# A new order for the prologue and layer 0 of a two-layer kernel: rank biases, x3, copies, matrices and the first down tile

## The chip, the cores and the metric

The kernel runs on one NeuronCore of one Trainium2 chip. The metric is the device time of one execution in microseconds (us), as the median of several runs. The engines are PE (TensorE, matrix products), ACT (ScalarE), DVE (VectorE), POOL (GpSimd) and SP (SyncE, which here only issues DMAs). Each engine works its own list of instructions in order, and they wait for each other by semaphores.

## The reference

The input x is [2, 1024, 256], beside a condition of [2, 256]. Two layers with residuals are computed in fp32:

```
# layer 0: a low-rank update of two base matrices, drawn from the condition
c = layernorm(cond) * gamma + beta
h = gelu(c @ W1 + bias1)
a1, b1, a2, b2 = split(h @ W2 + bias2)          # per batch, [256, rank 8] each
mid = gelu(x @ base_down + (x @ a2) @ b2^T)
x = x + (x + mid @ base_up^T + (mid @ b1) @ a1^T)
# layer 1: 4 experts, 2 of them chosen per batch by a gate, and a shared one
out = shared(x) + sum over chosen e of w[b, e] * mask[e] * (gelu(x @ ew1[e] + eb1[e]) @ ew2[e] + eb2[e])
x = x + out
```

The hidden width of each expert is 1024.

## The kernel before, in words

**Data.** x lies transposed in SBUF, in four blocks (`blk` 0 to 3) of 512 rows; blocks 0 and 1 are of batch b = 0, blocks 2 and 3 of b = 1. Each block is two tiles (k = 0, 1) of 128 x 512. Every fp32 operand is split into a rounded part (`_hi`) and the rest (`_lo`), and a product is three matmuls: lo by hi, hi by hi, hi by lo.

**Stages of the prologue.** PE starts with matmuls of ones (`spin`). Then, for each of two stages (stage 0 is the matrix into the middle, stage 1 the one out of it):

- `rank_side_a(stage, c)`, c = 0, 1: 8 matmuls of 32 rows by 256 over a chunk of W2, giving the factor `lr_a`. ACT copies it (`rank_a`).
- `rank_side_b(stage, lh)`, lh = 0, 1: 16 matmuls of 32 rows by 128 over another chunk, giving half `lh` of the factor `lr_b`. ACT copies each half (`rank_b`), and side b of lh = 1 may not start before the copy of lh = 0 is done. The chunk for stage 0, lh = 1 is loaded in two halves.
- `rank_bias`: bias2 is added with two matmuls over 8 rows. Stage 0 does its two with 256 columns each, and the third, 512 columns wide, puts down the biases of stage 1.
- `fold(stage, lh, b)`: two matmuls make lr_a by lr_b for one batch and one half. DVE adds the base matrix and splits the sum: `effective(stage, lh, b)` is three instructions, L516 (sum), L520 (hi), L522 (lo).

An fp32 matmul of the rank and fold parts shows as two entries on PE (so x4 for one fold), one with split operands as one.

**Layer 0.** `mid_high(blk)` is 8 matmuls of 128 x 512 with x_hi (L877, L879 for the first half, L883, L887 for the second), `mid_low(blk)` 4 with x_lo (L897). ACT rounds x (`x_half`) and computes `gelu_mid` (four activations a block, L374 and L375), DVE computes x_lo (`x0_rest`, L530) and mid_lo (`mid_split`, L547). `mid_down(blk)` is 12 matmuls (L772 to L774), six for each of two output tiles; it waits for the split middle and, tile by tile, for `effective(1, dt, b)`. Behind it the 12 visits of layer 1 follow without a break in the program.

**Order.** Everything is in an order that is written out by hand on each engine. SP issues all loads of the prologue up front in one queue; each has a semaphore of its own.

Of the kernel before, what the change touches and what calls it, by code (L numbers as in the profile page):

```python
# [6 lines left out]
P = 128  # L7
B = 2
T = 1024
D = 256  # L10
KT = D // P
RANK = 8
# [10 lines left out]
BLOCKS = B * HALVES  # L23
# [42 lines left out]
def build(nc, xT, small, w1, aux, w2, base, experts, out):  # L66
# [7 lines left out]
    with ctx:  # L74
# [179 lines left out]
        @block.sync  # L254
        def _(sp):
            sp.dma_start(par[:, :], small).then_inc(s_small, 16)

            def load_w2(stage, c):
                sp.dma_start(w2s[stage][:, c, :], w2[stage, c, :, :]).then_inc(s_w2[stage][c], 16)  # L259

            def load_x(blk):
                sp.dma_start(x[:, blk, :, :], xT[:, blk, :, :]).then_inc(s_x[blk], 16)  # L262

            def load_base(stage):
                sp.dma_start(bases[stage][:, :, :], base[stage, :, :, :]).then_inc(s_base[stage], 16)

            load_w2(0, 0)
            load_w2(0, 1)
            load_base(0)
            load_w2(0, 2)  # L270
            for i in range(2):
                half = slice(i * (CHUNK // 2), (i + 1) * (CHUNK // 2))
                sp.dma_start(w2_0[:, 3, half], w2[0, 3, :, half]).then_inc(s_w2[0][3 + i], 16)  # L273
            for k in range(KT):
                sp.dma_start(x[:, 0, k, :], xT[:, 0, k, :]).then_inc(s_x0[k], 16)  # L275
            load_x(1)
            load_w2(1, 0)
            load_x(2)
            load_w2(1, 1)
            load_w2(1, 2)  # L280
            load_x(3)
            load_w2(1, 3)
            sp.wait_ge(s_hc, 1)
            load_base(1)
            for q in range(PAIRS):
                sp.dma_start(landing[:, q, :], experts[E, :, q, :]).then_inc(s_land[q], 16)

            sp.wait_ge(s_route, 1)
            for unit in range(1, UNITS):
                b, s = divmod(unit - 1, TOPK)  # L290
                e = sp.value_load(top_int[0:1, b, s:s + 1], min_val=0, max_val=E - 1)
                src = experts[ds(e, 1), :, :, :].rearrange("e p q n -> (e p) q n")
                for q in range(PAIRS):
                    sp.wait_ge(s_wlo, (unit - 1) * PAIRS + q + 1)
                    sp.dma_start(landing[:, q, :], src[:, q, :]).then_inc(s_land[q], 16)

            for n, (unit, blk) in enumerate(VISITS):
                if unit and (unit - 1) % TOPK == TOPK - 1:
                    for k in range(KT):
                        if n == len(VISITS) - 1 and k == KT - 1:  # L300
                            for i in range(2):
                                half = slice(i * (N // 2), (i + 1) * (N // 2))
                                sp.wait_ge(s_evac, MID_TILES + n * KT + KT + i)
                                sp.dma_start(out[:, blk, k, half],
                                             x[:, blk, k, half]).then_inc(s_out, 16)
                        else:
                            sp.wait_ge(s_evac, MID_TILES + n * KT + k + 1)
                            sp.dma_start(out[:, blk, k, :], x[:, blk, k, :]).then_inc(s_out, 16)
            sp.wait_ge(s_out, 16 * (BLOCKS * KT + 1))
# [19 lines left out]
        def _(act):  # L329
# [25 lines left out]
            def rank_b(stage, lh):  # L355
                act.wait_ge(s_lrb, KT * stage + lh + 1)
                n = slice(lh * P, (lh + 1) * P)
                a.activation(lr_b[:, n], LRB_PS[stage][:, n], ACT.Identity).then_inc(s_lrb_sb, 1)

            def x_half(blk):  # L360
                act.wait_ge(s_x[blk] if blk else s_x0[1], 16)
                for k in range(blk == 0, KT):
                    a.activation(x_hi[:, blk, k, :], x[:, blk, k, :],
                                 ACT.Identity).then_inc(s_x0hi, 1)
# [3 lines left out]
            def gelu_mid(blk):  # L368
                if blk >= 2:
                    act.wait_ge(s_split, blk - 1)  # L370
                for j in range(2):
                    act.wait_ge(s_up, 2 * blk + j + 1)
                    src = up_ps[:, 2 * (blk % 2) + j, :]
                    a.activation(mid_hi[:, blk, j, :], src, ACT.Gelu)  # L374
                    a.activation(act_out[:, blk % 2, j, :], src, ACT.Gelu).then_inc(s_gelu, 1)  # L375
# [18 lines left out]
            gelu_mid(0)  # L394
            x_half(2)
            gelu_mid(1)
            act.wait_ge(s_fold, B * KT)
            rank_a(1)
            x_half(3)
            gelu_mid(2)  # L400
            rank_b(1, 0)
            rank_b(1, 1)

            def weight_hi(unit, q):
                act.wait_ge(s_land[q], 16 * (unit + 1))
                if unit >= 2:
                    act.wait_ge(s_dn, free_after(unit, q) + 1)
                a.activation(wset(unit, q)[0], landing[:, q, :], ACT.Identity).then_inc(s_whi, 1)
# [8 lines left out]
                                            accum_out=sums[:, 2 * h + i, k, b:b + 1])  # L417
                last.then_inc(s_xhi, 1)

            weight_hi(0, 0)  # L420
            weight_hi(0, 1)
            gelu_mid(3)
            weight_hi(0, 2)
            weight_hi(0, 3)
            a.preload_act_table(ACT.Gelu_apprx_tanh)
            for blk in range(BLOCKS):
                x1_half(blk)
# [25 lines left out]
        def _(dve):  # L453
# [72 lines left out]
            def x0_rest(blk, halves=range(KT)):  # L526
                for k in halves:
                    if blk or k:
                        dve.wait_ge(s_x0hi, blk * KT + k)
                    v.tensor_tensor(x_lo[:, blk, k, :], x[:, blk, k, :],  # L530
                                    x_hi[:, blk, k, :].bitcast(fp32),
                                    ALU.subtract).then_inc(s_x0lo, 1)
# [12 lines left out]
            def mid_split(blk):  # L545
                dve.wait_ge(s_gelu, 2 * blk + 2)
                v.tensor_tensor(mid_lo[:, blk, :, :], act_out[:, blk % 2, :, :],  # L547
                                mid_hi[:, blk, :, :].bitcast(fp32),
                                ALU.subtract).then_inc(s_split, 1)
# [9 lines left out]
            dve.wait_ge(s_x0[0], 16)  # L559
            v.tensor_copy(x_hi[:, 0, 0, :], x[:, 0, 0, :]).then_inc(s_x00, 1)  # L560
            dve.wait_ge(s_x00, 1)
            x0_rest(0, [0])
            effective(0, 1, 0)
            x0_rest(0, [1])
            x0_rest(1)
            effective(0, 0, 1)
            effective(0, 1, 1)
# [1 line left out]
            x0_rest(2)  # L569
            mid_split(1)  # L570
            x0_rest(3)
            effective(1, 0, 0)
            effective(1, 0, 1)
            mid_split(2)
            effective(1, 1, 0)
            effective(1, 1, 1)
            mid_split(3)
# [190 lines left out]
        def _(pe):  # L768
# [13 lines left out]
            def rank_bias(dst, at, n, start):  # L782
                mm(dst, aux_hi[:, 0:P], aux_hi[:, at:at + n], start=start, stop=False,
                   skip_group_check=True)
                return mm(dst, aux_hi[:, 0:P], aux_lo[:, at:at + n], start=False, stop=True,
                          skip_group_check=True)
# [60 lines left out]
            spin(1)  # L847
            rank_side_a(0, 1)
            rank_bias(LRB_PS[0], P + D, D, True)
            spin(2)  # L850
            rank_side_b(0, 0)
            rank_bias(down_ps[:, 1, :], P + 2 * D, 2 * D, True)
            fold(0, 0, 0)
            rank_side_b(0, 1, 0, RANK // 2)
            rank_side_b(0, 1, RANK // 2)
            fold(0, 0, 1)
            fold(0, 1, 0)
# [41 lines left out]
                        if k == KT - 1:  # L899
                            last.then_inc(s_up, 1)  # L900

            def mid_down(blk):
                b = blk // HALVES
                pe.wait_ge(s_split, blk + 1)
                if blk == 1:
                    pe.wait_ge(s_eff, 2 * KT * B)
                for dt in range(KT):
                    tile = blk * KT + dt
                    pe.wait_ge(s_eff, eff_at(1, dt, b))
                    if tile >= 4:  # L910
                        pe.wait_ge(s_evac, tile - 3)
                    for k in range(KT):
                        n = slice(dt * P, (dt + 1) * P)
                        last = product(down_ps[:, (blk % 2) * KT + dt, :], eff_hi[1][:, b, k, n],
                                       eff_lo[1][:, b, k, n], mid_hi[:, blk, k, :],
                                       mid_lo[:, blk, k, :], k == 0, k == KT - 1)
                    last.then_inc(s_mdown, 1)

            mid_high(0)
# [5 lines left out]
            mid_high(2)  # L925
            rank_side_a(1, 1)
            mid_low(2)
            rank_side_b(1, 0)
            mid_high(3)
            pe.wait_ge(s_eff, B * KT)  # L930
            fold(1, 0, 0)
            fold(1, 0, 1)
            rank_side_b(1, 1)
            mid_low(3)
            fold(1, 1, 0)
            fold(1, 1, 1)
            for blk in range(BLOCKS):
                mid_down(blk)

            def expert_up(g):  # L940
                n, q = divmod(g, PAIRS)
# [137 lines left out]
```

## Time and profile before

| | us |
|---|---|
| median of 3 runs | 314.52 (314.24 to 314.68) |
| the profiled execution | 314.2 |
| its span, first to last instruction | 312.4 |
| PE busy | 307.1 (98%) |
| ACT busy | 171.7 (55%) |
| DVE busy | 141.1 (45%) |
| start of the second tile of `mid_down(0)` | 38.31 |

Times in the rows are counted from the start of the span. 1.8 us of the profiled execution lie around the span. The busy share of PE is one over the whole; what an order of the prologue is worth is read from the starts of PE's blocks before 38.31 us.

### The profile page before, as it was taken

How to read it: one execution, taken by the hardware profiler on the slowest of the kernel's cores; microseconds unless marked ns; L12 is line 12 of the kernel's file. 1: busy time of each engine (PE TensorE's matmuls, PEld its weight loads, DVE VectorE, ACT ScalarE, POOL GpSimd, SP SyncE). 2: the span in 40 equal slices, each digit the busy share in tenths (PEclk: the TensorE clock that was granted, in tenths of full speed). 3: DMA queues.
4: the chain of work that ended last, by engine and by line, in shares of the span. 5: the costliest groups of instructions: out<-in, count | busy, mean ns of one | idle time of the engine just before them, and what ended most of it. 6: DMA issues, size and time to landing. Idle time of an engine off the chain costs nothing.

```text
span 312.4 us, 3935 instructions
## 1 busy us (share of the span) xinstructions
PE 307.1 (98%) x1536; PEld 252.1 (81%) x1536; DVE 141.1 (45%) x227; ACT 171.7 (55%) x287; POOL 1.4 (0%) x22
## 2 busy tenths in 40 slices
PE   7999999999999999999999999999999999999996
PEld 7676788888888888888888888888888888888885
DVE  2377698757455415346141554143371332412333
ACT  3557699754657453675536665454755445353530
POOL 1000000000000000000000000000000000000000
PEclk9999999999999999999999999999999999999999
DMA  7999500005222300032200224010010000000101
GB/s 278 405 430 414 237 3 0 0 2 184 85 69 76 125 0 2 17 117 68 69 1 0 69 68 134 0 69 0 0 69 0 0 0 3 0 0 0 69 0 67
DMA packets 6802, 24.46 MB, mean 78 GB/s; under 512 B 760, under 2 KB 1016, under 8 KB 5888
## 3 DMA queue, kind: packets, MB, share of 16 engines
q1 hardware_dynamic: 6624, 23.92, 20.8%
q10 hardware_dynamic: 160, 0.30, 0.3%
q8 instruction: 12, 0.20, 0.3%
q14 instruction: 6, 0.05, 0.1%
HBM read 22.12 MB, written 2.10 MB: 78 GB/s over the span
## 4 chain that ended last, share of the span: by engine, by line
PE 86%; DMA 6%; SPq 4%; DVE 2%; issue 1%; DVEq 0%
PE down_ps L772 15%; PE down_ps L773 15%; PE down_ps L774 15%; PE up_ps L774 14%; PE up_ps L772 14%; PE up_ps L773 14%; DMA w1s<-base 6%; SPq L259 2%; SPq L262 1%; DVE x L719 1%; DVE eff L516 0%; DVE eff_lo L522 0%; SPq L273 0%; DVE eff_hi L520 0%; SPq L275 0%
## 5 line engine op out<-in xcount | busy, mean ns | idle before, releaser
L738 DVE TENSOR_TENSOR h_lo<-act_out,h_hi 128x1024 fp32r<-128x1024 f32 x48 | 58.8, 1225 | 146.2 <-ACT act_out L386 146.2
L385 ACT ACTIVATE h_hi<-up_ps,bias_sel 128x512 fp32r<-128x512 f32 x64 | 44.1, 689 | 81.6 <-PE up_ps L774 81.2
L773 PE MATMUL down_ps<-h_hi,wa_hi 128*128 128x512 f32 (+1 forms) x130 | 50.2, 386 | 0.0
L772 PE MATMUL down_ps<-h_hi,wa_lo 128*128 128x512 f32 (+1 forms) x130 | 50.2, 386 | 0.0
L774 PE MATMUL down_ps<-h_lo,wa_hi 128*128 128x512 f32 (+1 forms) x130 | 50.2, 386 | 0.0
L772 PE MATMUL up_ps<-x_hi,wa_lo 128*128 128x512 f32 x128 | 49.9, 390 | 0.0
L774 PE MATMUL up_ps<-x_lo,wa_hi 128*128 128x512 f32 x128 | 49.9, 390 | 0.0
L773 PE MATMUL up_ps<-x_hi,wa_hi 128*128 128x512 f32 x128 | 49.8, 389 | 0.0
L386 ACT ACTIVATE act_out<-up_ps,bias_sel 128x512 f32<-128x512 f32 x64 | 43.6, 682 | 0.0
L385 ACT ACTIVATE h_hi<-up_ps,par 128x512 fp32r<-128x512 f32 x32 | 22.0, 688 | 30.1 <-PE up_ps L774 29.8
L772 PEld LDWEIGHTS down_ps<-h_hi,wa_lo 128*128 128x128 f32 x130 | 24.4, 188 | 5.0
L773 PEld LDWEIGHTS down_ps<-h_hi,wa_hi 128*128 128x128 f32 x130 | 24.4, 188 | 5.0
L774 PEld LDWEIGHTS down_ps<-h_lo,wa_hi 128*128 128x128 f32 x130 | 24.4, 188 | 4.9
L773 PEld LDWEIGHTS up_ps<-x_hi,wa_hi 128*128 128x128 f32 x128 | 24.1, 188 | 5.0
L772 PEld LDWEIGHTS up_ps<-x_hi,wa_lo 128*128 128x128 f32 x128 | 24.0, 188 | 5.0
L774 PEld LDWEIGHTS up_ps<-x_lo,wa_hi 128*128 128x128 f32 x128 | 24.0, 188 | 4.9
L772 PE MATMUL up_ps<-x_hi,wb_lo 128*128 128x512 f32 x64 | 24.9, 389 | 0.0
L774 PE MATMUL up_ps<-x_lo,wb_hi 128*128 128x512 f32 x64 | 24.9, 389 | 0.0
L773 PE MATMUL down_ps<-h_hi,wb_hi 128*128 128x512 f32 x64 | 24.9, 389 | 0.0
L773 PE MATMUL up_ps<-x_hi,wb_hi 128*128 128x512 f32 x64 | 24.9, 389 | 0.0
L772 PE MATMUL down_ps<-h_hi,wb_lo 128*128 128x512 f32 x64 | 24.9, 389 | 0.0
L774 PE MATMUL down_ps<-h_lo,wb_hi 128*128 128x512 f32 x64 | 24.9, 389 | 0.0
(144 smaller groups left out, 336.6 us busy)
## 6 DMA issues: line engine op xcount, KB each, us to landing
landing<-experts SPq DMA_DIRECT2D x20, 512.0 KB, 4.2
w<-w SPq DMA_DIRECT2D x7, 1024.0 KB, 16.3
yT<-x SPq DMA_DIRECT2D x7, 256.0 KB, 2.0
x<-xT SPq DMA_DIRECT2D x3, 512.0 KB, 17.0
w<-w SPq DMA_DIRECT2D x2, 512.0 KB, 11.4
x<-xT SPq DMA_DIRECT2D x2, 256.0 KB, 12.0
par<-small SPq DMA_DIRECT2D x1, 313.0 KB, 4.1
w1s<-w ACTq DMA_DIRECT2D x1, 256.0 KB, 4.3
```

The costliest lines, as they stand in the source:

```text
L259: sp.dma_start(w2s[stage][:, c, :], w2[stage, c, :, :]).then_inc(s_w2[stage][c], 16)
L262: sp.dma_start(x[:, blk, :, :], xT[:, blk, :, :]).then_inc(s_x[blk], 16)
L385: a.activation(h_hi[:, g % RING, j, :], src, ACT.Gelu_apprx_tanh, **bias(j))
L386: a.activation(act_out[:, pair % 2, j, :], src, ACT.Gelu_apprx_tanh, **bias(j)).then_inc(s_gelu, 1)
L719: last = v.scalar_tensor_tensor(x[:, blk, dt, p:q], psum[:, at + p - lo:at + q - lo], third_w[:, unit - 1, third:third + 1], x[:, blk, dt, ...
L738: v.tensor_tensor(h_lo[:, g % RING, :, :], act_out[:, g % 2, :, :], h_hi[:, g % RING, :, :].bitcast(fp32), ALU.subtract).then_inc(s_split, 1)
L772: mm(dst, w_lo, v_hi, start=start, stop=False)
L773: mm(dst, w_hi, v_hi, start=False, stop=False)
L774: return mm(dst, w_hi, v_lo, start=False, stop=stop)
```

## The change

No instruction is added or removed, apart from waits that repeat one that is met. What moves:

- SP: the load of x3 goes ahead of the load of W2 chunk (1, 2).
- ACT: `x_half(3)` ahead of `rank_a(1)`; `gelu_mid(3)` ahead of `rank_b(1, 1)` and of all four `weight_hi(0, q)`.
- DVE: `effective(0, 1, 0)` ahead of the x_lo of block 0; `mid_split(2)` ahead of the four `effective(1, ...)`.
- PE: the wide `rank_bias` ahead of the last two spins; the first half of `rank_side_b(0, 1)` ahead of `fold(0, 0, 0)`; `mid_high(3)` ahead of `rank_side_b(1, 0)` and `mid_low(3)` right behind that; the first half (k = 0) of the first down tile between the stage 1 folds of lh = 0 and lh = 1.

```diff
@@ SP
             load_w2(1, 1)
+            load_x(3)
             load_w2(1, 2)
-            load_x(3)
             load_w2(1, 3)
@@ ACT
             gelu_mid(1)
+            x_half(3)
             act.wait_ge(s_fold, B * KT)
             rank_a(1)
-            x_half(3)
             gelu_mid(2)
             rank_b(1, 0)
+            gelu_mid(3)
             rank_b(1, 1)
...
-            weight_hi(0, 0)
-            weight_hi(0, 1)
-            gelu_mid(3)
-            weight_hi(0, 2)
-            weight_hi(0, 3)
+            for q in range(PAIRS):
+                weight_hi(0, q)
@@ DVE
             dve.wait_ge(s_x00, 1)
-            x0_rest(0, [0])
             effective(0, 1, 0)
-            x0_rest(0, [1])
+            x0_rest(0)
             x0_rest(1)
...
             x0_rest(3)
+            mid_split(2)
             effective(1, 0, 0)
             effective(1, 0, 1)
-            mid_split(2)
             effective(1, 1, 0)
@@ PE
             rank_bias(LRB_PS[0], P + D, D, True)
+            rank_bias(down_ps[:, 1, :], P + 2 * D, 2 * D, True)
             spin(2)
             rank_side_b(0, 0)
-            rank_bias(down_ps[:, 1, :], P + 2 * D, 2 * D, True)
+            rank_side_b(0, 1, 0, RANK // 2)
             fold(0, 0, 0)
-            rank_side_b(0, 1, 0, RANK // 2)
             rank_side_b(0, 1, RANK // 2)
...
-            def mid_down(blk):
+            def mid_down(blk, dt, ks=range(KT)):
                 b = blk // HALVES
                 pe.wait_ge(s_split, blk + 1)
...
+                for k in ks:
+                    last = product(down_ps[:, tile % 4, :], eff_hi[1][:, b, k, n],
+                                   eff_lo[1][:, b, k, n], mid_hi[:, blk, k, :],
+                                   mid_lo[:, blk, k, :], k == 0, k == KT - 1)
+                if KT - 1 in ks:
                     last.then_inc(s_mdown, 1)
...
             mid_low(2)
+            mid_high(3)
             rank_side_b(1, 0)
-            mid_high(3)
+            mid_low(3)
             pe.wait_ge(s_eff, B * KT)
             fold(1, 0, 0)
             fold(1, 0, 1)
             rank_side_b(1, 1)
-            mid_low(3)
+            mid_down(0, 0, [0])
             fold(1, 1, 0)
             fold(1, 1, 1)
-            for blk in range(BLOCKS):
-                mid_down(blk)
+            mid_down(0, 0, [1])
+            mid_down(0, 1)
+            for blk in range(1, BLOCKS):
+                for dt in range(KT):
+                    mid_down(blk, dt)
```

Lines of the changed kernel below `weight_hi` are 2 or 3 lower than before (L791 is L788, L831 is L828, L516 is L514).

PE, stage 0 from the bias matmuls of LRB on, before (`w_0` is the chunk of W2, `h_diag` the hidden condition, `ones` a spin):

```order
L783 MATMUL up_ps<-aux_hi 128x256
L785 MATMUL up_ps<-aux_lo,aux_hi 128x256
L779 MATMUL up_ps<-ones 128x128 x2
L791 MATMUL up_ps<-w_0,h_diag 32x128 x16
L783 MATMUL down_ps<-aux_hi 128x512
L785 MATMUL down_ps<-aux_lo,aux_hi 128x512
L831 MATMUL down_ps<-lr_b,lr_a 128x128 x2
L791 MATMUL up_ps<-w_0,h_diag 32x128 x16
L831 MATMUL down_ps<-lr_b,lr_a 128x128 x4
```

The same place of the changed kernel:

```order
L780 MATMUL up_ps<-aux_hi 128x256
L782 MATMUL up_ps<-aux_lo,aux_hi 128x256
L780 MATMUL down_ps<-aux_hi 128x512
L782 MATMUL down_ps<-aux_lo,aux_hi 128x512
L776 MATMUL up_ps<-ones 128x128 x2
L788 MATMUL up_ps<-w_0,h_diag 32x128 x24
L828 MATMUL down_ps<-lr_b,lr_a 128x128 x2
L788 MATMUL up_ps<-w_0,h_diag 32x128 x8
L828 MATMUL down_ps<-lr_b,lr_a 128x128 x4
```

The wide bias matmuls no longer stand between side b of lh = 0 and what follows it, and of the 16 matmuls of lh = 1 eight now come ahead of the first fold.

PE, stage 1 from `mid_low(2)` on, before:

```order
L897 MATMUL up_ps<-x_lo,eff_hi 128x512 x4
L791 MATMUL down_ps<-w_1,h_diag 32x128 x16
L877 MATMUL up_ps<-x_hi,eff_hi 128x512
...
L831 MATMUL down_ps<-lr_b,lr_a 128x128 x4
L791 MATMUL down_ps<-w_1,h_diag 32x128 x16
L897 MATMUL up_ps<-x_lo,eff_hi 128x512 x4
L831 MATMUL down_ps<-lr_b,lr_a 128x128 x4
L772 MATMUL down_ps<-mid_hi,eff_lo 128x512
```

And in the changed kernel:

```order
L894 MATMUL up_ps<-x_lo,eff_hi 128x512 x4
L874 MATMUL up_ps<-x_hi,eff_hi 128x512
...
L788 MATMUL down_ps<-w_1,h_diag 32x128 x16
L894 MATMUL up_ps<-x_lo,eff_hi 128x512 x4
L828 MATMUL down_ps<-lr_b,lr_a 128x128 x4
L788 MATMUL down_ps<-w_1,h_diag 32x128 x16
L769 MATMUL down_ps<-mid_hi,eff_lo 128x512
L770 MATMUL down_ps<-mid_hi,eff_hi 128x512
L771 MATMUL down_ps<-mid_lo,eff_hi 128x512
L828 MATMUL down_ps<-lr_b,lr_a 128x128 x4
L769 MATMUL down_ps<-mid_hi,eff_lo 128x512
```

`mid_low(3)` has moved ahead of the first folds, and three matmuls of the first down tile stand where it was.

DVE, from x_lo of block 3 on, before (`w1s` holds the base matrix of stage 1 by then):

```order
L530 TENSOR_TENSOR x_lo<-x,x_hi 128x512 x2
L516 TENSOR_TENSOR eff<-down_ps,w1s 128x256
L520 CAST eff_hi<-eff 128x2x128
L522 TENSOR_TENSOR eff_lo<-eff,eff_hi 128x2x128
L516 TENSOR_TENSOR eff<-down_ps,w1s 128x256
L520 CAST eff_hi<-eff 128x2x128
L522 TENSOR_TENSOR eff_lo<-eff,eff_hi 128x2x128
L547 TENSOR_TENSOR mid_lo<-act_out,mid_hi 128x1024
```

In the changed kernel:

```order
L528 TENSOR_TENSOR x_lo<-x,x_hi 128x512 x2
L545 TENSOR_TENSOR mid_lo<-act_out,mid_hi 128x1024
L514 TENSOR_TENSOR eff<-down_ps,w1s 128x256
L518 CAST eff_hi<-eff 128x2x128
L520 TENSOR_TENSOR eff_lo<-eff,eff_hi 128x2x128
```

The split of block 2's middle no longer stands between the matrices of lh = 0 and those of lh = 1.

## Rows read from the trace of the kernel before

**Rows 1.** The page: busy us (share of span) of each engine; PE's granted clock

```profile
PE 307.1 (98%) x1536; PEld 252.1 (81%) x1536; DVE 141.1 (45%) x227; ACT 171.7 (55%) x287; POOL 1.4 (0%) x22
...
PEclk9999999999999999999999999999999999999999
```

**Rows 2.** Windows: us, busy (x) of PE, PEld, DVE, ACT, POOL, clock, DMA

```profile
38.31:304.00 265.69, 265.69 (x1173) 220.01 (x1174) 117.72 (x173) 149.89 (x248) 0.00 (x0) 1.00 0.12 38
```

**Rows 3.** Timeline of PE, stage 0: start, us, instructions, [idle <-releaser]

```profile
12.01 0.71 PE L779 MATMUL up_ps<-ones 128*128 128x128 f32 x4
12.96 1.12 PE L791 MATMUL up_ps<-w,h_diag 128*32 128x128 f32 x32 [0.23 <-DMA w<-w]
14.01 0.49 PE L783 MATMUL down_ps<-aux_hi 8*128 8x512 f32 x1
...
14.66 0.71 PE L831 MATMUL down_ps<-lr_b,lr_a 128*128 128x128 f32 x4
15.31 1.12 PE L791 MATMUL up_ps<-w,h_diag 128*32 128x128 f32 x32
16.35 1.21 PE L831 MATMUL down_ps<-lr_b,lr_a 128*128 128x128 f32 x8
17.32 0.48 PE L877 MATMUL up_ps<-x_hi,eff_hi 128*128 128x512 f32 x1
```

**Rows 4.** Timeline of ACT: copies of lr_b, and the start of gelu_mid(2)

```profile
14.15 0.28 ACT L358 ACTIVATE lr_b<-up_ps 128x128 f32<-128x128 f32 x1 [1.43 <-PE up_ps L791]
...
30.32 0.58 ACT L374 ACTIVATE mid_hi<-up_ps 128x512 fp32r<-128x512 f32 x1
...
32.22 0.30 ACT L358 ACTIVATE lr_b<-down_ps 128x128 f32<-128x128 f32 x1
```

**Rows 5.** Timeline of DVE: x_hi of the first tile, stage 1 matrices, mid_split(2)

```profile
16.64 0.42 DVE L560 CAST x_hi<-x 128x512 fp32r<-128x512 f32 x1
...
33.44 0.43 DVE L516 TENSOR_TENSOR eff<-down_ps,w1s 128x256 f32<-128x256 f32 x1 [2.22 <-issue]
...
35.92 1.22 DVE L547 TENSOR_TENSOR mid_lo<-act_out,mid_hi 128x1024 fp32r<-128x1024 f32 x1
37.06 0.42 DVE L516 TENSOR_TENSOR eff<-down_ps,w1s 128x256 f32<-128x256 f32 x1
```

**Rows 6.** Timeline of PE: second half of mid_high(0), start of mid_high(1)

```profile
18.51 0.73 PE L883 MATMUL up_ps<-x_hi,eff_hi 128*128 128x512 f32 x2
...
20.45 0.39 PE L877 MATMUL up_ps<-x_hi,eff_hi 128*128 128x512 f32 x1
```

**Rows 7.** Lines L262 (x1, x2, x3) and L259 (chunk (1, 2)): issue, landing

```profile
L262 SPq DMA_DIRECT2D x<-xT x3: 432/986/1028, 5.2 to 10.3; - x3
...
DMA to landing us min/median/max: 12.8/17.0/19.0
...
L259 SPq DMA_DIRECT2D w<-w x1: 1833/1833/1833, 8.4 to 8.4; - x1
...
DMA to landing us min/median/max: 19.7/19.7/19.7
```

**Rows 8.** Timeline of PE, stage 1

```profile
27.82 1.19 PE L897 MATMUL up_ps<-x_lo,eff_hi 128*128 128x512 f32 x4
...
32.66 1.13 PE L831 MATMUL down_ps<-lr_b,lr_a 128*128 128x128 f32 x8 [0.46 <-ACT lr_b L358]
33.72 1.12 PE L791 MATMUL down_ps<-w,h_diag 128*32 128x128 f32 x32
34.77 1.19 PE L897 MATMUL up_ps<-x_lo,eff_hi 128*128 128x512 f32 x4
35.80 1.05 PE L831 MATMUL down_ps<-lr_b,lr_a 128*128 128x128 f32 x8
36.61 0.48 PE L772 MATMUL down_ps<-mid_hi,eff_lo 128*128 128x512 f32 x1
...
38.31 0.50 PE L772 MATMUL down_ps<-mid_hi,eff_lo 128*128 128x512 f32 x1
```

More of the change, by code:

```diff
@@ L906, in mid_down @@
                     pe.wait_ge(s_eff, 2 * KT * B)
[L907 to L916, printed above, removed]
+                tile = blk * KT + dt
+                pe.wait_ge(s_eff, eff_at(1, dt, b))
+                if tile >= 4:
+                    pe.wait_ge(s_evac, tile - 3)
+                n = slice(dt * P, (dt + 1) * P)
+                for k in ks:
[3 more added lines that the diff above has]
+                if KT - 1 in ks:
                     last.then_inc(s_mdown, 1)
```

## The prediction

> **What bounds the kernel now.** I read the page first. PE is busy for 307.1 of 312.4 us, at full granted clock throughout (2.4 GHz) [rows 1]. The windows say where that is already complete: from 38.31 to 304 us PE is busy for 265.69 of 265.69 us, 1173 matmuls at 0.227 us each [rows 2]. No wait is left there, so nothing that the change moves behind 38.31 can gain, and whatever it makes of the time at which the second tile of mid_down(0) starts (38.31, the last of [rows 8]) is passed on one for one to the end. So I need a single number: when the same matmul starts in the changed kernel. The work ahead of it is the same, so only waits and the small costs of changing from one kind of matmul to another can differ.
>
> Next I read PE's timeline from 12 to 38 us, start by start, since the ends of matmuls overlap. Four waits stand in it. (1) 12.65 to 12.96: side b (0, 0) awaits its chunk, 0.31; the row shows 0.23, but the row before overlaps its follower by some 0.07 elsewhere (14.66 + 0.71 against 15.31) [rows 3]. (2) The second half of mid_high(0) starts at 18.51, while four matmuls after 17.32 would be done at 18.34: 0.17 for effective(0, 1, 0) [rows 3, 6]. (3) fold(1, 0, 0) at 32.66 awaits a copy of lr_b that ran on ACT from 32.22 to 32.52, behind gelu_mid(2) [rows 4, 8]. The row says 0.46; by starts it is 0.6. (4) The tile at 38.31: six matmuls after 36.61 take 0.35 + 5 x 0.23 = 1.5, so 0.2 of wait, for effective(1, 1, 0), which DVE began at 37.06, right behind mid_split(2) [rows 5, 8]. Together 1.3 us, and no rearrangement of this stretch can give more.
>
> **Prices.** Start to start, from [rows 3, 8]: a full side b of lh 1.05; four fp32 entries between other blocks 0.65; eight 0.97; after split-operand matmuls eight take 0.81 (35.80 to 36.61); mid_low with a rank block ahead 1.03 (34.77 to 35.80); a split-operand matmul 0.23, the first behind a rank block 0.34, since 1.03 less three of 0.23 leaves that. A copy of lr_b starts on ACT 1.19 after side b (12.96 to 14.15), lasts 0.28, and PE goes on 0.14 after its end (32.52 to 32.66) [rows 3, 4].
>
> **The front, stage 0: it loses.** The wide rank_bias comes at 12.01 and costs 2 x 0.23 = 0.46 there, without the change of kind that made it 0.65 at 14.01 [rows 3]. The spins start at 12.47, side b (0, 0) at 12.47 + 0.65 = 13.12. The chunk landed before 12.96, so wait (1) is gone and the start is 0.16 later than before. But the bias matmuls had stood just where lr_b was being copied. Now the first half of side b (0, 1), which may not start before that copy either, is next: side b is through at 14.17, the copy is released at 13.12 + 1.19 + 0.28 + 0.14 = 14.73. That is a new wait of 0.56. Its bounds: 0.42 if PE goes on at the copy's end, 0.7 if the row of ACT is late by as much again. Half of side b costs 0.60 (half of the matmuls, 0.43, and the whole change of kind, 0.17; from below 0.52, half a row, from above 0.63), so fold(0, 0, 0) starts at 15.33, not 14.66; it ends at 15.98, the other half at 16.58 against 16.35, the folds at 17.55.
>
> The Trainium skill ("ScalarE: Activation LUTs", Rules for kernel authors) budgets about 0.3 us for an activation and 0.83 ns an element. For this copy of 128 elements that is an estimate of 0.41 us where the row has 0.28, so by it the new wait would be 0.13 longer and the time that much later. I go by the row.
>
> mid_high(0) needs x_hi of the first tile, which DVE makes behind effective(0, 0, 0). Before it was ready at 16.64 + 0.42 = 17.06, 2.40 after the fold began [rows 3, 5], and PE was not held. Now it is ready at 15.33 + 2.40 = 17.73 and PE starts at 17.79, 0.47 later than 17.32. Some comes back at once: DVE takes effective(0, 1, 0) ahead of x_lo, its fold is through at about 17.86, and hi is there 0.75 later, before PE needs it at 17.79 + 1.02 = 18.81. Wait (2) is gone. x_lo is later in exchange: DVE is free at 19.05, and two x_lo end at 20.3, where PE wants the second at 20.30. So mid_high(1) starts at about 20.78 instead of 20.45 [rows 6]. **Subtotal: +0.33.** Bounds +0.1 to +0.5.
>
> **Stage 1: it gains.** From 20.45 to 27.82 before shows no wait, so mid_low(2) starts at 28.15. x3 was issued last of its line, at 10.3, and landed 19.0 later at 29.3; the chunk ahead of it landed at 8.4 + 19.7 = 28.1 [rows 7]. The queue works in order, 1 MB for the chunk against 0.5 MB for x3. Swapped, x3 lands 1.2 (29.3 - 28.1) after the chunk (1, 1), that is, a full chunk's time (twice 1.2) earlier than before, at 26.9; the chunk (1, 2) then lands at 29.3. ACT has x_hi by 28.0, before mid_high(3) wants it. PE: mid_low(2) 28.15 to 29.18 (1.03, no rank block behind it); mid_high(3) eight matmuls and the change behind them, 1.93, to 31.11; side b (1, 0) to 32.16, its chunk there 1.8 before; mid_low(3) 1.03 to 33.19. The copy of lr_b, whose wait (3) cost 0.6, starts at 31.11 + 1.19 = 32.30 and is done at 32.6, covered by mid_low(3). gelu_mid(2) takes 1.9 (30.32 to 32.22) [rows 4] from 29.2, so ACT is free at 31.2. The folds at 33.19 take 0.98 (the 1.06 of 32.66 less the restart), side b (1, 1) 1.05, to 35.22. The piece of the down tile, 0.34 + 2 x 0.23 = 0.80, needs effective(1, 0, 0): fold at 33.19, DVE 0.78 later (32.66 to 33.44) and 1.25 of work, 35.2. It just fits. It covers the copy of (1, 1): 34.17 + 1.48 + 0.14 = 35.79 against 36.02. Folds 0.81 to 36.83, second piece to 37.62.
>
> There wait (4) is met again. mid_down(0, 1) needs effective(1, 1, 0), whose fold starts at 36.02. DVE is no longer held by mid_split(2) (moved ahead; gelu_mid(2) ends at 31.2, so it runs in DVE's idle 2.22 us [rows 5]), but it must still await the fold: 0.70 to 0.78 after its start, then 1.25 until PE starts (37.06 to 38.31) [rows 5, 8]: 36.02 + 0.70 + 1.25 = 37.97. **The tile starts at 37.97 instead of 38.31.** A wait of 0.35 is left, bounds 0.2 and 0.5.
>
> **The sum.** 37.97 - 38.31 = -0.34 us. The profiled execution took 314.2 (312.4 and 1.8 around it); changed it would be 313.9. The median is 314.5, 0.3 above the profiled one, so the median after is 314.5 - 0.3 = **314.2 us**. The bounds of the terms give -0.7 to 0.0. What a measurement of this kernel can tell from no change is 0.2%, 0.63 us: this forecast, 0.1%, is inside it.
>
> **What hides the parts costed at nothing.** weight_hi(0, q) behind gelu_mid(3), and mid_split(3), come no later than before; behind 38.31 everything on ACT and DVE moves with PE. The change of SP's order moves the chunk (1, 2) by 1.2 us into a slack of 1.8. If gelu_mid(3) on ACT runs late, rank_b(1, 1) is queued behind it and fold(1, 1, 0) behind that: it may end at 35.38 and PE has another 0.23, so it decides from 0.4 us late on.
>
> **Rivals.**
> - *More than 0.63 faster.* The new wait of 0.56 does not exist or the chunk (0, 2) lands late in ordinary executions: wait (1) was 0.31 in an execution 0.3 us under the median. If the chunk usually lands 0.3 later, the kernel before pays all of it and the changed one, with 0.16 of slack, half. That gives -0.5; with the upper bounds of the terms -0.8, 313.7 us. For it: the gap between 314.2 and 314.5 must lie somewhere. Against it: nothing shows where. Chance 0.17.
> - *Slower: x3 is late.* ACT now has x_half(3) in front of rank_a(1) and gelu_mid(2), and PE has mid_high(3) in front of side b (1, 0). Should x3 land no earlier than 29.3, because transfers of the queue share the bandwidth, x_hi's first tile is there at 29.9 and PE waits 0.7, with nothing later to absorb it: 37.97 + 0.7 = 38.7, +0.4, 314.9 us. It decides the sign from x3 at 28.9 on, and is over 0.63 slower from 29.6 on. Against: the four landings of the queue follow one another in the order of issue. Chance 0.10, of which 0.06 over 0.63.
> - *No gain: the front's loss is bigger.* With all its bounds, +0.5 and not +0.33, and the last wait 0.5, the sum is 0.0, 314.5 us. The price of the copy by the Trainium skill's page "ScalarE: Activation LUTs", above, would take 0.13 of that. Chance 0.18.
> - *The forecast,* -0.1 to -0.6: 0.55.
>
> Faster by over 0.2%: 0.17. Slower by over 0.2%: 0.06. Within: 0.77. Range: from -0.8 to +0.4 around the median, and 0.1 for the medians' own spread at the upper side: 313.6 to 315.0. The forecast's own range is 313.9 to 314.5.
>
> **What the new profile would show.** Right: side b (0, 0) at 13.1 with no DMA ahead of it; an idle of about 0.5 before its sequel, released by ACT's lr_b; mid_high(0) at 17.8; mid_high(1) at 20.8; no wait for lr_b at the folds of stage 1; the second tile of mid_down(0) at 38.0, behind a wait of some 0.35 for eff_lo. Wrong: PE idle for x_hi before mid_high(3), for lr_b before fold(1, 1, 0), or any idle behind 38 us.

## The result: 0.3% slower

| | before | after |
|---|---|---|
| median of 21 runs, us | 314.32 (314.06 to 314.68) | 315.29 (314.31 to 316.89) |
| ratio | | 1.0032, 95% interval 1.0026 to 1.0038 |
| profiled execution, us | 314.2 | 315.28 |
| its span, us | 312.4 | 313.5 |
| second tile of mid_down(0) starts, us | 38.31 | 39.45 |

The forecast was 314.2 with a range of 313.6 to 315.0, and it gave a time of over 0.2% above the old one a chance of 0.06; the kernel is 0.97 us slower than before. (The forecast started from 314.52, the median of 3 runs; with 21 runs the kernel before takes 314.32.) The span grew by 1.1 us, and the second tile of mid_down(0) starts 1.14 us later. So all of it arises ahead of that tile, and is passed on one for one, as forecast. These are PE's busy time and granted clock from the page after, and its instruction queue (packets, MB, share of 16 engines); they answer to [rows 1]:

```profile
PE 307.9 (98%) x1536; PEld 252.9 (81%) x1536; DVE 141.3 (45%) x227; ACT 172.1 (55%) x287; POOL 1.4 (0%) x22
...
PEclk9999999999999999999999999999999999999999
...
q8 instruction: 12, 0.20, 0.2%
```

The timeline of PE after, for the blocks of [rows 3, 6, 8]:

```profile
12.58 0.71 PE L776 MATMUL up_ps<-ones 128*128 128x128 f32 x4
13.22 1.12 PE L788 MATMUL up_ps<-w,h_diag 128*32 128x128 f32 x32
14.84 0.67 PE L788 MATMUL up_ps<-w,h_diag 128*32 128x128 f32 x16 [0.50 <-ACT lr_b L358]
15.44 0.71 PE L828 MATMUL down_ps<-lr_b,lr_a 128*128 128x128 f32 x4
17.06 0.67 PE L788 MATMUL up_ps<-w,h_diag 128*32 128x128 f32 x16 [0.91 <-DMA w<-w]
17.66 1.22 PE L828 MATMUL down_ps<-lr_b,lr_a 128*128 128x128 f32 x8
18.63 0.48 PE L874 MATMUL up_ps<-x_hi,eff_hi 128*128 128x512 f32 x1
...
22.12 0.40 PE L874 MATMUL up_ps<-x_hi,eff_hi 128*128 128x512 f32 x1
...
29.51 1.19 PE L894 MATMUL up_ps<-x_lo,eff_hi 128*128 128x512 f32 x4
30.54 0.40 PE L874 MATMUL up_ps<-x_hi,eff_hi 128*128 128x512 f32 x1
...
34.55 1.05 PE L828 MATMUL down_ps<-lr_b,lr_a 128*128 128x128 f32 x8
35.54 1.12 PE L788 MATMUL down_ps<-w,h_diag 128*32 128x128 f32 x32
36.61 0.47 PE L769 MATMUL down_ps<-mid_hi,eff_lo 128*128 128x512 f32 x1
...
37.39 1.05 PE L828 MATMUL down_ps<-lr_b,lr_a 128*128 128x128 f32 x8
38.20 0.48 PE L769 MATMUL down_ps<-mid_hi,eff_lo 128*128 128x512 f32 x1
...
39.45 0.47 PE L769 MATMUL down_ps<-mid_hi,eff_lo 128*128 128x512 f32 x1 [0.31 <-DVE eff_lo L520]
```

Against the forecast's starts (13.12, 14.73, 15.33, 15.98, ...) the first three are 0.1 late, as the whole prologue of this execution is, and then the second half of side b (0, 1) starts at 17.06, not 15.98. It waits 0.91 us for a DMA, for which the forecast had no wait at all. From 22.12 on each block is 1.34 to 1.37 later than forecast (20.78, 28.15, 29.18, 33.19, 36.02), and the last one 1.48. In between, mid_high(0) starts 0.84 late (18.63 for 17.79).

The load awaited is the second half of chunk (0, 3) of W2, which side b (0, 1) reads; line L273 issues it at 3.7 us. Before, it landed 11.8 us after its issue, and after, 13.4. Before:

```profile
L273 SPq DMA_DIRECT2D w<-w x1: 446/446/446, 3.7 to 3.7; - x1
...
DMA to landing us min/median/max: 11.8/11.8/11.8
```

After:

```profile
L273 SPq DMA_DIRECT2D w<-w x1: 441/441/441, 3.7 to 3.7; - x1
...
DMA to landing us min/median/max: 13.4/13.4/13.4
```

SP issued the same loads in the same order up to there. What is new on the DMA engines from 14 to 15.5 us is one packet of another queue, and the loads' own queue (q1) moves 17 packets fewer in that time. Queues in that window, before and then after:

```profile
q1 hardware_dynamic: 216, 0.61, 101.2%
```

```profile
q1 hardware_dynamic: 199, 0.60, 98.4%
q8 instruction: 1, 0.02, 3.7%
```

The queue of kind "instruction" moves one packet of 16 KB (0.02 MB); 3.7% of 16 engines times 1.5 us are 0.88 us on one engine. Before, its first packet starts at 18.80, when stage 0 has all its chunks; after, at 14.95, in the middle of the last one. All 12 packets of the queue make 0.20 MB. By the Trainium skill ("Runtime: NRT & Kernel Launch", Instruction fetch mechanics) a sequencer fetches its program over a DMA queue of its own in blocks of 16 KiB, 256 instructions; the size of the packets agrees. PE alone has over 3,000 instructions here (1536 matmuls, 1536 weight loads), 12 such blocks, and ACT and DVE have under 300 each, so the queue is taken to be PE's by its size. The page calls the cost of a block boundary mostly hidden; here one costs 1 us.

### The profile page after: what moved, and what is told of

The parts are those of the page before. It is cut to its first block, busy times and chain, and to the rows that moved or that the text cites. A ratio compares the mean times of both kernels' runs of the same rounds, so it can differ in the third digit from the quotient of the medians.

```text
span 313.5 us, 3939 instructions
## 1 busy us (share of the span) xinstructions
PE 307.9 (98%) x1536; PEld 252.9 (81%) x1536; DVE 141.3 (45%) x227; ACT 172.1 (55%) x287; POOL 1.4 (0%) x22
## 3 DMA queue, kind: packets, MB, share of 16 engines
HBM read 22.12 MB, written 2.10 MB: 77 GB/s over the span
## 4 chain that ended last, share of the span: by engine, by line
PE 92%; DMA 4%; DVE 1%; SPq 1%; issue 0%; DVEq 0%
PE down_ps L769 15%; PE down_ps L771 15%; PE down_ps L770 15%; PE up_ps L771 14%; PE up_ps L770 14%; PE up_ps L769 14%; DMA w<-w 4%; PE up_ps L894 1%; PE down_ps L788 1%; PE down_ps L828 1%; PE up_ps L880 1%; DVE x L716 1%; PE up_ps L884 1%; PE up_ps L874 1%; PE up_ps L876 0%; SPq L259 0%
## 6 DMA issues: line engine op xcount, KB each, us to landing
w<-w SPq DMA_DIRECT2D x7, 1024.0 KB, 16.4
x<-xT SPq DMA_DIRECT2D x3, 512.0 KB, 17.1
```

## The experiments

In what follows "the packet" is the first one of the instruction queue, and "the chunk" the second half of (0, 3).

Theory A: the new order brings this packet forward, and it delays the chunk in flight. Theory B: the late chunk has nothing to do with the order. Theory C: stage 1 of the change costs the time.

**Which half.** `front_only` is the kernel before with the new PE and DVE order of stage 0, `back_only` the kernel before with everything else of the change:

```diff
 # front_only, against before
+            rank_bias(down_ps[:, 1, :], P + 2 * D, 2 * D, True)
             spin(2)
             rank_side_b(0, 0)
-            rank_bias(down_ps[:, 1, :], P + 2 * D, 2 * D, True)
+            rank_side_b(0, 1, 0, RANK // 2)
             fold(0, 0, 0)
-            rank_side_b(0, 1, 0, RANK // 2)
...
-            x0_rest(0, [0])
             effective(0, 1, 0)
-            x0_rest(0, [1])
+            x0_rest(0)
```

> The kernel before with stage 0 of the change alone (PE: wide rank bias ahead of the spins, half of side b (0, 1) ahead of the first fold; DVE: effective(0, 1, 0) ahead of x_lo). In the changed kernel the second half of the chunk (0, 3) landed at 17.0 us instead of 15.5, one packet of 16 KB of the instruction queue (q8) having started at 14.95 instead of 18.80. Theory A (the packet comes early because of the new front order, and whatever lands behind it is late): packet near 15, the chunk near 17.0, mid_high(1) starts near 22.0, and of this 1.6 us the old wait for lr_b in stage 1 (0.6) absorbs a part: +0.7 to +1.1 us against before. Theory B (the packet is not tied to the front): chunk at 15.5, mid_high(1) at 20.8, and the time within 0.2 us of before. Theory C (stage 1 of the change costs the time, the front is harmless): no change either, and the other half of the change shows +0.9.

Measured 315.50, ratio 1.0041 (1.0028 to 1.0054): +1.2 us, a little more than the +0.7 to +1.1 expected. Packet at 14.91, the chunk at 17.0, the tile at 39.49. This is what theory A says.

> The kernel before with stage 1 of the change alone (x3 ahead of chunk (1, 2), x_half(3) and gelu_mid(3) earlier, mid_split(2) earlier, mid_high(3) and mid_low(3) earlier, first piece of the down tile between the folds). Theory A: packet of the instruction queue near 18.8 as before, chunk (0, 3) at 15.5, the second tile of mid_down(0) near 37.65, -0.5 to -0.7 us. Theory B: the same. Theory C (stage 1 costs the time): +0.9 us, with waits in stage 1.

Measured **313.65, ratio 0.9977 (0.9968 to 0.9986)**, 10 runs within 0.12 us. Packet at 18.18. Stage 1 gains 0.64 us, as the forecast's own terms for it say (-0.34 less +0.33 is -0.67), and theory C falls. This is the version that beats both kernels. Its tile starts at 37.84, 0.47 ahead of the 38.31 of before, and the profiled execution is 0.5 shorter (313.68 for 314.2), so by the traces the gain is nearer 0.5 than 0.64. On PE's timeline:

```profile
37.84 0.47 PE L770 MATMUL down_ps<-mid_hi,eff_lo 128*128 128x512 f32 x1 [0.31 <-DVE eff_lo L520]
```

**Which move of the front.** Each alone in the kernel before:

```diff
 # bias_only
+            rank_bias(down_ps[:, 1, :], P + 2 * D, 2 * D, True)
             spin(2)
             rank_side_b(0, 0)
-            rank_bias(down_ps[:, 1, :], P + 2 * D, 2 * D, True)
```
```diff
 # split_only
+            rank_side_b(0, 1, 0, RANK // 2)
             fold(0, 0, 0)
-            rank_side_b(0, 1, 0, RANK // 2)
```

> The kernel before with one move alone: the wide rank bias ahead of the spins. It should trade the 0.3 us wait for the chunk (0, 2) against a wait for the copy of lr_b at fold(0, 0, 0): fold at 14.73, +0.07 against before, no change of time (within 0.1 us) if the packet stays near 18. If the packet comes near 15 here already, the moved bias is what brings it forward, and the time is +1 us.

Measured 315.10, ratio 1.0027 (1.0017 to 1.0036), 0.7 us over the 314.37 of the kernel before beside it: the moved bias alone brings the packet forward. The other 0.5 of front_only it does not explain. Packet at 14.67, chunk at 16.9, and on PE's timeline a wait for the copy and then one for the chunk:

```profile
14.59 0.68 PE L831 MATMUL down_ps<-lr_b,lr_a 128*128 128x128 f32 x4 [0.50 <-ACT lr_b L358]
15.21 0.66 PE L791 MATMUL up_ps<-w,h_diag 128*32 128x128 f32 x16
16.94 0.67 PE L791 MATMUL up_ps<-w,h_diag 128*32 128x128 f32 x16 [1.07 <-DMA w<-w]
```

> The kernel before with one move alone: half of side b (0, 1) ahead of fold(0, 0, 0). fold 0.6 later, mid_high(0) 0.4 later, most of it absorbed by the wait for lr_b in stage 1: 0 to +0.3 us if the packet stays near 18. If it comes near 15, this move is what brings it forward, and the time is +1 us.

Measured 314.43, ratio 1.0001 (0.9992 to 1.0010). Packet at 18.49. The split costs nothing by itself.

**Fewer entries on PE ahead of the wait.** If the packet is PE's program, its time should depend on how many instructions PE has behind it. They are counted here in entries: one fp32 spin is two matmuls and two weight loads, four entries.

```diff
 # after_spin11, after_spin7
-            spin(15)
+            spin(11)     # or spin(7)
```

> The changed kernel with 7 spins at the start instead of 15: 32 fewer matmul and weight load entries on PE ahead of stage 0; the first matmul that matters still waits for the condition at 7.1 us. Theory A (the packet is the fetch of PE's next 16 KB of program, due after a fixed number of PE instructions): the packet comes 32 entries later, at about 17 us or later, the chunk lands at 15.5 again, and the time is 0.9 to 1.2 us under that of the changed kernel. Theory B (packet and late landing don't depend on PE's count): 315.3 as the changed kernel. If fewer spins leave PE at the lower clock, the granted clock of the first 10 us shows it and stage 0 is longer.

Measured 317.05, ratio 1.0085 (1.0072 to 1.0098): missed. PE stood idle 2.86 us ahead of the condition product, and the granted clock was 0.84 from 5 to 10 us and 0.82 from 10 to 15, where it is 1.00 with 15 spins. The packet did come later (19.98), and the chunk was in at 15.7, but slower matmuls cover that up. This is the profiled execution, the fastest of five (315.86); the other four took 316.7 to 317.2, were not traced, and stay unexplained.

> The changed kernel with 11 spins at the start instead of 15: 16 fewer entries on PE. Theory A: the packet comes about 16 entries later, near 15.3 to 16.0 us, and hits a chunk that is nearly in: a time between those with 7 and 15 spins. Theory B: as the changed kernel, 315.3.

Measured 315.67 (314.1 to 317.29), on three levels: three runs at 314.1 to 314.2, six at 315.2 to 315.8, three at 317.0 to 317.3. The profiled one took 314.2, with the packet at 16.47 and the chunk at 15.7. The other levels weren't traced, but most of them go with the clock: the three runs at 317 had a mean granted clock of 0.988 to 0.989, five of the six in the middle 0.993 to 0.995, the three fast ones and one at 315.2 had 1.00. So this kernel says of the packet only that 314.1 is to be had when it is late. I needed fewer entries without idling.

```diff
 # after_wide, and in the same way back_wide, bias_wide, before_wide
-            spin(15)
+            spin_wide(4, 480)
...
+            def spin_wide(times, n):
+                for _ in range(times):
+                    mm(up_ps[:, 3, 0:n], ones[:, :], ones[:, 0:1].to_broadcast([P, n]), start=True,
+                       stop=True)
```

> The changed kernel with the 15 opening spins of 128 columns replaced by 4 of 480 columns: the same columns and time on PE, 44 fewer matmul and weight load entries, so that the clock is kept warm. Theory A (16 KB of PE's program are fetched after a count of entries; the packet delays the load in flight): in every run the packet comes after the chunk (0, 3) is in (15.7 us), and the time is 314.1 to 314.3, the fastest of the three levels of the kernel with 11 spins. Theory B (the packet's time is chance, or tied to something else than the count): 315.3 in most runs, as the changed kernel.

Measured **314.13, 11 runs from 313.98 to 314.29**, ratio 0.9994 (0.9985 to 1.0003). The opening spins take 5.39 us, as the 15 do. Packet at 16.51; what is late behind it now is x1 (issued at 5.1, landed 14.4 later, at 19.5, where before it was 12.8 and 18.0), and mid_high(1) needs it only at 21.04. PE's timeline:

```profile
15.98 0.67 PE L793 MATMUL up_ps<-w,h_diag 128*32 128x128 f32 x16
16.57 1.22 PE L833 MATMUL down_ps<-lr_b,lr_a 128*128 128x128 f32 x8
17.82 0.47 PE L879 MATMUL up_ps<-x_hi,eff_hi 128*128 128x512 f32 x1
...
21.04 0.39 PE L879 MATMUL up_ps<-x_hi,eff_hi 128*128 128x512 f32 x1
...
38.34 0.47 PE L769 MATMUL down_ps<-mid_hi,eff_lo 128*128 128x512 f32 x1 [0.31 <-DVE eff_lo L520]
```

The second half of side b starts at 15.98 and mid_high(0) at 17.82: the forecast's 15.98 and 17.79.

> A control: the kernel before with the 4 wide opening spins in place of 15, nothing else. If the wide spins are neutral by themselves (theory A needs that), 314.3 as before, with chunk (0, 3) in at 15.8 and the packet at 16.5 or later. If the wide spins gain 1 us here too, the gain of the changed kernel with wide spins says nothing about the packet.

Measured 314.34, ratio 1.0001 (0.9992 to 1.0010): wide spins are neutral.

> The kernel before with the moved wide rank bias (0.8 us slower by itself, packet at 14.67, chunk (0, 3) at 16.9) and the wide spins. Theory A: packet after 16, chunk at 15.8, the time back at 314.3 to 314.4. Theory B (the moved bias costs the time by its own order): 315.1 again.

Measured 314.38, ratio 1.0003 (0.9994 to 1.0012): the 0.7 us of the moved bias are gone, with the packet at 18.17 and the chunk at 15.8. Theory B falls: moving the bias is free when the packet stays late.

> Stage 1 of the change alone, with the wide spins: a candidate for the fastest. Both theories: 313.65, as without them, if the packet stays behind chunk (0, 3) and x0.

Measured 313.66, ratio 0.9979 (0.9970 to 0.9988): as back_only.

> Stage 1 of the change alone (313.65 us before), with the 15 opening spins of 128 columns replaced by 22 of 88: the same columns, 28 more entries. Theory A: the packet comes up to 28 entries earlier (count near 317 instead of 345), that is at about 15.5 to 17 us, and either x0 or the chunk (0, 3) lands late: 313.7 to 314.7, more than stage 1 alone. Theory B: 313.65 again.

```diff
 # back_more, against back_only; spin takes a width
-            spin(15)
+            spin(22, 88)
```

Measured 319.57, ratio 1.0177 (1.0163 to 1.0191): of no use as a test of the time. 22 narrow spins took 9.69 us and not 5.4, and side b started 5 us late. The 88 columns are not the reason: the condition product behind the spins, the same in both kernels, is slow too. Opening and condition product, before and then in back_more:

```profile
0.99 5.39 PE L779 MATMUL up_ps<-ones 128*128 128x128 f32 x30 [0.99 <-POOL ones L313]
7.12 1.02 PE L841 MATMUL up_ps<-cnorm,w1s 128*128 128x2 f32 x8 [0.73 <-DVE cnorm L484]
```
```profile
0.99 9.69 PE L777 MATMUL up_ps<-ones 128*128 128x88 f32 x44 [0.99 <-POOL ones L313]
10.48 1.77 PE L839 MATMUL up_ps<-cnorm,w1s 128*128 128x2 f32 x8
```

In the kernel before, the opening matmuls start 0.21 us apart until 4.6 us and 0.11 apart from 4.8 on. In back_more they are 0.21 apart to their end, and those of 128 columns behind the condition product too; no step comes before 15 us. That is the factor of two between the clock's levels of 1.2 and 2.4 GHz (the kernel with 7 spins has 0.21 too, at 8.6 us, where its granted clock had fallen), though the windows print 1.00 for this stretch. The packet came at 17.44, with 192 entries behind PE and PE busy throughout the window from 15 to 20 us.

**Where the edge is.** The changed kernel with the opening spins' columns kept and the entries cut in steps, and then put back elsewhere:

```diff
 # after_w13, after_w11, after_w9
-            spin(15)
+            spin_wide(13, 148)     # or (11, 175), (9, 213)
```
```diff
 # after_w13_late, after_w9_late: the same, and behind the condition product
-            spin(3)
+            spin_wide(5, 77)
```

> The changed kernel with 13 opening spins of 148 columns in place of 15 of 128: the same columns, 8 entries fewer. So far the packet left at PE's wait for the copy of lr_b where PE had done 249 entries or more by then (changed kernel, front_only, bias_only) and did not where it had done 242 or fewer. Here PE has done about 248. Theory A with a threshold near 245: packet at 14.9, chunk (0, 3) at 17.0, 315.3 in most runs.

Measured 314.13 (0.9994, 0.9985 to 1.0003): my threshold was wrong, 8 entries fewer already suffice.

> The same with 11 spins of 175 columns, 16 entries fewer, as in the kernel with 11 short spins but with PE kept busy. About 240 entries at the wait: at the edge. Theory A: no run at 317, and the runs either at 314.1 or at 315.3.

Measured 314.30 (0.9995, 0.9986 to 1.0004), all runs from 314.01 to 314.47.

> The same with 9 spins of 213 columns, 24 entries fewer, about 232 at the wait. Theory A: the packet comes at the next wait of PE, near 16.5, and all runs are at 314.1. If not the count but the width or the heat of the spins did it, this kernel stands nearer to 315.3 than to 314.1.

Measured 314.21 (0.9993, 0.9984 to 1.0002).

> The converse: the changed kernel with the 13 opening spins (314.1), and 5 spins of 77 columns in place of the 3 of 128 behind the condition product, so that the 8 entries taken out ahead are put back 2 us later. Theory A (the count of entries that PE has done when it is held by the wait decides): packet near 14.8 and chunk (0, 3) near 17.0 again, 315.2 to 315.4. If the shape of the opening spins decides, it stays at 314.1 to 314.3 (up to 0.1 more for the longer spins).

Measured **315.42**, ratio 1.0043 (1.0028 to 1.0057), with the packet at 15.00, inside the wait for the copy that ends at 15.24, and the chunk landing 13.4 after its issue, at 17.1: the time is back with the 8 entries, 2 us further on in the program.

> Its control: the same late spins behind 9 opening spins, 16 entries fewer in all. Theory A: below the threshold still, 314.2 to 314.3. If the late spins cost time by themselves, this kernel shows it.

Measured 314.54, ratio 1.0007 (0.9997 to 1.0016). The late spins cost about 0.3 of their own (314.21 without them); the other 0.9 of after_w13_late are the packet.

Entries that PE has behind it while it waits for the copy of lr_b, from windows that end inside the wait (us, busy (x) of PE, PEld, ...). The changed kernel, with 13 spins, and with 13 and the late spins:

```profile
0.00:14.80 14.80, 13.35 (x120) 11.24 (x120) 4.14 (x14) 7.16 (x11) 1.41 (x22) 1.00 0.88 335
```
```profile
0.00:14.50 14.50, 12.20 (x116) 9.91 (x116) 4.14 (x14) 7.16 (x11) 1.41 (x22) 1.00 0.87 335
```
```profile
0.00:15.20 15.20, 13.75 (x120) 11.71 (x120) 4.15 (x14) 7.16 (x11) 1.41 (x22) 1.00 0.88 337
```

| kernel | entries at the wait (PE + PEld) | packet starts, us | chunk in, us | median, us |
|---|---|---|---|---|
| changed | 240 | 14.95 | 17.0 | 315.29 |
| front_only | 240 | 14.91 | 17.0 | 315.50 |
| bias_only | 240 | 14.67 | 16.9 | 315.10 |
| after_w13_late | 240 | 15.00 | 17.1 | 315.42 |
| after_w13 | 232 | 16.43 | 15.7 | 314.13 |
| after_w11 | 224 | 18.11 | 15.7 | 314.30 |
| after_w9_late | 224 | 16.72 | 15.6 | 314.54 |
| after_w9 | 216 | 16.50 | 15.9 | 314.21 |
| after_wide | 196 | 16.51 | 15.9 | 314.13 |
| bias_wide | 196 | 18.17 | 15.8 | 314.38 |
| before, split_only (no such wait) | | 18.80, 18.49 | 15.5, 15.8 | 314.32, 314.43 |

With 240 entries behind PE at this wait the packet starts within 0.25 us of the wait's end; with 232 or fewer it doesn't, and starts 1.6 us after it at the earliest. Shown is that at this wait the count decides, and that the late chunk goes with the early packet every time. What sends the packet in general is open. The kernel before has its 240 entries at about the same time and fetches only at 18.80, with 339 behind it; after_w11 (224 entries) fetches at 18.11, later than after_w13 (232) and after_w9 (216); and back_more fetched with 192. So it is no fixed count of entries done. In the kernel before PE meets no such wait, and it looks as if the packet leaves where PE is held by a semaphore with enough of the block used up. That is only argued, and back_more, where PE was busy around the packet, doesn't bear it out.

**The DVE order.**

```diff
 # after_wide_dve, against after_wide
+            x0_rest(0, [0])
             effective(0, 1, 0)
-            x0_rest(0)
+            x0_rest(0, [1])
```

> The changed kernel with wide spins and DVE's old order in stage 0 (x_lo of the first tile ahead of effective(0, 1, 0)). In the changed kernel with wide spins mid_low(0) took 1.17 us and not 0.91, for x_lo came late; with the old order PE waits about 0.3 for effective(0, 1, 0) at mid_high(0) instead. If the two cancel, 314.13 as with the new order; if the new DVE order is what the front loses, 313.9.

Measured 314.13, ratio 0.9994 (0.9985 to 1.0003): the two orders cancel.

## Why the prediction was wrong

It failed in one step of the front: "it ends at 15.98, the other half at 16.58". That the second half of side b (0, 1) may start at 15.98 took for granted that its chunk lands at the time it did before (15.5), since the loads of SP ahead of it are untouched. It landed at 17.0, behind a packet of PE's own program that started at 14.95, and the block started at 17.06. The price is the changed kernel less the same order without the early packet, 315.29 - 314.13 = 1.16 us; the range reached 0.5 above the kernel before. The sum had no term for a transfer other than the loads of SP. The profile held the hint: the instruction queue has a row on the page (12 packets), and x1 to chunk (1, 0) took 4 us in the kernel before (18.0 to 21.9) where 1 MB takes 2.4.

The other steps, read in the kernel without the collision (after_wide) and in the changed one:

- **One for one behind 38.31: right.** +1.14 at the tile, +1.1 in the span.
- **Wait (1) gone, 0.46 for the bias, the new wait for the copy: right.** 13.22, 14.84 and 15.44 against 13.12, 14.73 and 15.33, with the execution 0.1 late from its start. The 0.28 of the copy held; the 0.41 that the forecast estimated from the Trainium skill ("ScalarE: Activation LUTs", Rules for kernel authors) would have given 14.96 with that shift. The row there is for an activation whose bias is a pointer operand, and this copy has none.
- **mid_high(0) at 17.79, and wait (2) gone: right** without the collision (17.82; its second half at 18.83, 1.01 later). With it wait (2) is back: the folds are late, effective(0, 1, 0) with them, and the second half starts at 19.89, 1.26 after 18.63. These 0.25 and the 0.26 of the next point, on top of the 0.84 of mid_high(0), make up the 1.34 of mid_high(1).
- **mid_high(1) at 20.78: undersized.** 21.04. I let the two x_lo end at 20.3 "where PE wants the second at 20.30", and PE waited: mid_low(0) takes 1.17 and not 0.91, which is the 0.26. In the changed kernel too, DVE's x_lo are four in a row behind effective(0, 1, 0), and PE's four matmuls with them stretch (DVE, then PE):

```profile
20.21 2.49 DVE L528 TENSOR_TENSOR x_lo<-x,x_hi 128x512 fp32r<-128x512 f32 x4
```
```profile
20.95 1.33 PE L894 MATMUL up_ps<-x_lo,eff_hi 128*128 128x512 f32 x4
```

- **Stage 1: right.** x3 at 26.8, no wait for x_hi or lr_b; 22.12 to 37.39 took 15.27 against a forecast 15.24. back_only gives -0.64 for -0.67 by its median, and -0.47 at the tile.
- **The last wait: 0.1 undersized.** From the fold to the tile 2.06 (37.39 to 39.45), forecast 1.95; DVE starts 0.70 behind the fold as forecast, and PE goes on 1.36 after that, not 1.25.
- **The sum without the packet:** forecast -0.34, measured -0.2 (0.9994, an interval that holds no change as well). So even undisturbed the full change is worth less than its stage 1 alone (314.13 against 313.65): the front gives 0.5 away, where the forecast had 0.33 and a bound of 0.5.
- **Rivals.** None of them named this. "No gain" let the front lose up to 0.5, which it does without the packet (314.13 against 313.65), and the packet comes on top; "slower" had a late DMA, but x3, and x3 came when forecast.

## What to carry to other kernels

A reorder on one engine can move that engine's program fetch, and where the DMA engines are fully used (98 to 101% here), the load in flight lands late, here by a microsecond and more. So when a stage waits for loads, read the row of the instruction queue for the time of its packets beside the landings, and test a surprising loss by changing the number of small instructions ahead of it at constant work (here 15 spins to 13, -1.16 us). Test the parts of a mixed change apart: half a microsecond and more of real gain sat in one half of it, and the other half took it back.

## What the runs showed of the hardware

- One 16 KB packet of the instruction queue took 0.88 us, and the load in flight landed 1.1 to 1.5 us late: chunk (0, 3) at 16.9 to 17.1 for 15.5 to 15.9 with the packet at 14.7 to 15.0; x1 at 19.4 to 19.5 for 18.0 to 18.3 with it at 16.4 to 16.7. By the landing of chunk (1, 0), at 21.8 to 22.0 in all of these kernels, it was the same for all.
- At PE's wait for the copy of lr_b 8 entries decide over it, and nearly always alike: 20 of 21 runs of the changed kernel took 314.99 or more, one 314.31.
- PE held for 2.86 us up to 7.2 us, after 7 spins, was followed by a mean granted clock of 0.84 and 0.82 in the windows of 5 to 10 and 10 to 15 us, a mix of the levels of 2.4 and 1.2 GHz. With 11 spins and a hold of 1.03 us the profiled execution stayed at 1.00, but 8 of the 12 runs showed a mean of 0.988 to 0.995. With the wide spins (holds of up to 0.9 us) no run fell below 0.999, apart from one with the late spins at 0.995.
- Opening matmuls of ones start 0.21 us apart and then 0.11 apart; the step came at 4.8 us in the kernel before and not before 15 us in back_more, where side b started 5 us late.
